# The middle unit's low parts on GpSimd in the power iterations of a graph network

## The edit

`AT = 2` names the middle one (0 to 4) of a tile's five units. Its subtraction is no longer issued on VectorE but on GpSimd, with the same operands, once `high` has been raised for that unit; it raises a semaphore of its own, `low_p`, once a tile, and `low` counts four a tile. TensorE's sum and VectorE's next weighing into the same `gw` unit wait for the one that belongs to the unit.

```diff
@@ -2115,6 +2115,7 @@
                 F, GW = (D, 2 * D + 2) if first else (2 * D, 2 * D)
                 SU = 10
                 NS = SC // SU
+                AT = 2
                 with ExitStack() as ctx:
                     ot = sb(name + "_ot", [T, 2, 2, SC * T], F8, ctx)
                     gw = sb(name + "_gw", [T, NS, SU, GW], F32, ctx)
@@ -2125,12 +2126,19 @@
                     sem = lambda n: take_sem(ctx, f"{name}_{n}")
                     targets_in = [sem(f"targets_in{i}") for i in range(2)]
                     sources_in = [sem(f"sources_in{i}") for i in range(2)]
-                    gathered, weighted, high, low, widened, summed, first_half, added = map(
-                        sem, ["gathered", "weighted", "high", "low", "widened", "summed", "first_half", "added"])
+                    gathered, weighted, high, low, low_p, widened, summed, first_half, added = map(
+                        sem, ["gathered", "weighted", "high", "low", "low_p", "widened", "summed", "first_half", "added"])
                     block = ctx.enter_context(nc.Block())
 
                     def unit(eng, sem, t, n, i, off=1):
                         after(eng, sem, t, 2 * NS, NS * n + i + off, eng is not nc.vector)
+
+                    def lowered(eng, t, n, i, back=0):
+                        apart = eng is not nc.vector
+                        if i == AT:
+                            after(eng, low_p, t, 2, n + 1 - back, apart)
+                        else:
+                            after(eng, low, t, 2 * (NS - 1), (NS - 1) * (n - back) + i - (i > AT) + 1, apart)
 
                     @block.sync
                     def _(sp):
@@ -2161,7 +2169,7 @@
 
                         def total(t, n, i):
                             unit(pe, widened, t, n, i)
-                            unit(pe, low, t, n, i)
+                            lowered(pe, t, n, i)
                             if i == 0:
                                 after(pe, added, t, 2, n - 1, True)
                             for j in range(SU):
@@ -2176,7 +2184,7 @@
                         def weigh(t, n, i):
                             b = (NS * n + i) % 2
                             unit(dve, gathered, t, n, i)
-                            unit(dve, low, t, n, i, 1 - NS)
+                            lowered(dve, t, n, i, 1)
                             g, o = gps[:, b, 0:SU, 0:F], gw[:, i, :, :]
                             w = weights[:, bass.ds(t * 2 + n, 1), SU * i:SU * i + SU, :].rearrange("p a c h -> p (a c) h")
                             if first:
@@ -2186,6 +2194,8 @@
                             nc.vector.tensor_tensor(heads, g, w.unsqueeze(3).to_broadcast([T, SU, H, D]), ALU.mult).then_inc(weighted, 1)
 
                         def lowest(t, n, i):
+                            if i == AT:
+                                return
                             b = (NS * n + i) % 2
                             unit(dve, high, t, n, i)
                             nc.vector.tensor_tensor(halves[:, b, :, 1, :], gw[:, i, :, :], halves[:, b, :, 0, :].bitcast(F32),
@@ -2216,6 +2226,16 @@
                             unit(act, summed, t, n, i, -1)
                             nc.scalar.activation(halves[:, b, :, 0, :], gw[:, i, :, :], ACT.Copy).then_inc(high, 1)
                         skewed(act, NS, [(0, highest), (0, widen)])
+
+                    @block.gpsimd
+                    def _(pool):
+                        def lowest(t, n, i):
+                            if i == AT:
+                                b = (NS * n + i) % 2
+                                unit(pool, high, t, n, i)
+                                nc.gpsimd.tensor_tensor(halves[:, b, :, 1, :], gw[:, i, :, :], halves[:, b, :, 0, :].bitcast(F32),
+                                                        ALU.subtract).then_inc(low_p, 1)
+                        skewed(pool, NS, [(0, lowest)])
 
             def attention(name, l, pick_src, pick_dst, w_edge, rest2):
```

## What the kernel has to compute

```python
def _segment_softmax(scores, seg, num_segments):
    m = jax.ops.segment_max(scores, seg, num_segments=num_segments)
    e = jnp.exp(scores - m[seg])
    z = jax.ops.segment_sum(e, seg, num_segments=num_segments)
    return e / z[seg]
...
for l in range(L_LAYERS):                       # 2 layers
    x = ent
    h = _layernorm(x, ln_gamma[l], ln_beta[l])
    s_h = _node_scores(h, W_h[l], att_h[l])
    s_t = _node_scores(h, W_t[l], att_t[l])
    s_r = _node_scores(relation_embed, W_r[l], att_r[l])
    scores = jax.nn.leaky_relu(s_h[src] + s_t[dst] + s_r[edge_type])
    w = _segment_softmax(scores, src, n)
    A = (1.0 - ALPHA) * w
    Z = jnp.broadcast_to(h[:, None, :], (n, HEADS, DIM))
    aZ0 = ALPHA * h[:, None, :]
    for _ in range(POW_ITER):                   # 3 power iterations
        msg = A[:, :, None] * Z[dst]
        Z = jax.ops.segment_sum(msg, src, num_segments=n) + aZ0
    conv = Z.reshape(n, HEADS * DIM) @ W_o[l]
    ent = conv + x
return ent
```

## Baseline

| | before |
| --- | --- |
| median of 3 runs | 4806.59 us (4804.35 to 4813.03) |
| profiled execution, its own time | 4809.53 us |
| span of the profiled execution | 4807.8 us |
| mean granted TensorE clock | 0.839 |
| TensorE matmul busy | 3641.0 us (76%) |
| VectorE busy | 3795.1 us (79%) |
| ScalarE busy | 2948.4 us (61%) |
| GpSimd busy | 157.8 us (3%) |
| VectorE weighing (line 2186), 750 times | 1115.0 us |
| VectorE low parts (line 2191), 750 times | 1117.9 us |
| TensorE idle before its sum, ended by the low part | 117.3 us |

### Its profile

How to read it: one execution, slowest core, us unless ns; L and a number is a source line. 1 busy time by engine, 2 the same in 40 slices (tenths; PEclk the granted TensorE clock), 3 DMA queues, 4 the chain that set the end, 5 groups by cost and what they waited for, 6 DMA issues and landing times. The chain is left out here.

```text
span 4807.8 us, 140245 instructions
## 1 busy us (share of the span) xinstructions
PE 3641.0 (76%) x56405; PEld 3267.6 (68%) x56406; DVE 3795.1 (79%) x4337; ACT 2948.4 (61%) x2795; POOL 157.8 (3%) x113
## 2 busy tenths in 40 slices
PE   1667777777758747688699979954778869998994
PEld 0556666666635427677599979942767759997994
DVE  4999877777721235799899989953579989999995
ACT  0999805777720023588588868832358858876883
POOL 0323300000000000000000000000000000000000
PEclk9766658999987755799899989965579989998996
DMA  1111183333344229433233223302943323323330
GB/s 37 45 62 53 40 304 123 136 136 136 136 172 144 89 85 325 178 106 108 81 110 111 94 103 110 115 14 93 328 169 109 109 77 115 110 88 110 109 113 17
DMA packets 115348, 565.07 MB, mean 118 GB/s; under 512 B 21346, under 2 KB 22370, under 8 KB 111964
## 3 DMA queue, kind: packets, MB, share of 16 engines
q1 hardware_dynamic: 104364, 501.02, 29.4%
q10 hardware_dynamic: 10800, 61.44, 3.1%
HBM read 479.37 MB, written 83.05 MB: 117 GB/s over the span
## 5 line engine op out<-in xcount | busy, mean ns | idle before, releaser
L2157 PE MATMUL f_l_spread_gps<-f__parts,f_l_spread_ot 128*128 128x128 bf16 (+1 forms) x22500 | 1193.8, 212 | 170.1 <-DMA f_l_spread_ot<-onehots 136.6
L2217 ACT ACTIVATE f_l_spread_halves<-f_l_spread_gw 128x1280 fp32r<-128x1280 f32 (+1 forms) x750 | 958.0, 1277 | 552.2 <-PE f_l_spread_aps L2168 331.2
L2157 PEld LDWEIGHTS f_l_spread_gps<-f__parts,f_l_spread_ot 128*128 128x128 fp8e4 x22500 | 1086.5, 98 | 235.9 <-DMA f_l_spread_ot<-onehots 137.8
L2168 PE MATMUL f_l_spread_aps<-f_l_spread_halves,f_l_spread_wide 128*128 128x256 f32 (+1 forms) x7500 | 1075.2, 290 | 118.2 <-DVE f_l_spread_halves L2191 117.3
L2186 DVE TENSOR_TENSOR f_l_spread_gw<-f_l_spread_gps,f__w_edge 128x1280 f32<-128x1280 f32 x750 | 1115.0, 1487 | 38.7 <-PE f_l_spread_gps L2157 38.1
L2191 DVE TENSOR_TENSOR f_l_spread_halves<-f_l_spread_gw,f_l_spread_halves 128x1280 fp32r<-128x1280 f32 (+1 forms) x750 | 1117.9, 1491 | 1.9 <-ACT f_l_spread_halves L2217 1.7
L2168 PEld LDWEIGHTS f_l_spread_aps<-f_l_spread_halves,f_l_spread_wide 128*128 128x128 f32 x7500 | 941.8, 189 | 143.5 <-issue 134.6
L2210 ACT ACTIVATE f_l_spread_wide<-f_l_spread_ot 128x1280 fp32r<-128x1280 fp8e4 x750 | 943.1, 1257 | 0.0
L953 ACT ACTIVATE f_out<-f_psT 128x1024 fp8e4<-128x1024 f32 (+1 forms) x350 | 325.3, 938 | 253.6 <-PE f_psT L894 246.2
L856 DVE TENSOR_TENSOR f_out<-iotab,f_lows 128x1024 fp8e4<-128x1024 bf16 (+1 forms) x350 | 371.2, 1103 | 6.1 <-DVE f_lows L850 6.0
L642 ACT ACTIVATE arranged<-sent 128x3600 bf16<-128x3600 bf16 x25 | 228.9, 9158 | 90.5 <-DVE sent L497 90.5
(11 more groups left out here) (269 smaller groups left out, 3916.4 us busy)
## 6 DMA issues: line engine op xcount, KB each, us to landing
f_l_spread_ot<-onehots SPq DMA_DIRECT2D x300, 800.0 KB, 4.3
onehots<-f_out ACTq DMA_DIRECT2D x75, 800.0 KB
f_ids<-f_id_dram SPq DMA_DIRECT2D x25, 1600.0 KB, 8.0
f_near_count<-edge_counts SPq DMA_DIRECT2D x50, 800.0 KB, 4.3
f_l_otd<-onehots SPq DMA_DIRECT2D x50, 800.0 KB
f_l_ots<-onehots SPq DMA_DIRECT2D x50, 800.0 KB, 6.8
f_l_os<-onehots SPq DMA_DIRECT2D x50, 800.0 KB, 7.3
attr<-in_edge_attr SPq DMA_DIRECT2D x24, 1024.0 KB, 5.1
```

The source lines that it names most:

```text
L2157: last = nc.tensor.matmul(gps[:, (NS * n + i) % 2, j, 0:F], ot[:, n, 0, c * T:(c + 1) * T], table[:, c // BCH, part, :], start=(part == 0) ...
L2168: last = nc.tensor.matmul(aps[:, n, 0:2 * GW], wide[:, (NS * n + i) % 2, j, :], halves[:, (NS * n + i) % 2, j, :, :].rearrange("p k w -> p ...
L2217: nc.scalar.activation(halves[:, b, :, 0, :], gw[:, i, :, :], ACT.Copy).then_inc(high, 1)
```

## Forecast, written ahead of the run

TensorE was taken to set the pace in later iterations, VectorE in first ones; +35 us and -43 us sum to -8 us, from 4807 to 4799 us, range 4770 to 4850.

## Measured

Change in run time: +0.82%.

| | before | after |
| --- | --- | --- |
| median | 4807.13 us (4 runs, 4804.35 to 4813.03) | 4846.75 us (4 runs, 4843.76 to 4851.54) |
| ratio | 1 | 1.0082, 95% interval 1.0064 to 1.0099 |
| span of the profiled execution | 4807.8 us | 4849.8 us |

The change makes the kernel 0.8% slower. Lines have moved in the changed kernel: TensorE's gather is line 2165, its sum 2176, the small copy of the weights' two columns on VectorE 2191, the weighing 2194, VectorE's low part 2201, the two operations that keep a tile's sum 2208 and 2210, ScalarE's high part 2227, and GpSimd's low part 2236.

The account below looks back on a forecast made before the run.

Parts of the forecast that it names:

- the first iterations: First power iteration of each layer, 50 tiles: VectorE sets the pace, 0.85 us a tile kept of 1.40, -43 us.
- the six iterations: Three power iterations of each of two layers, 25 tiles each: the only stretches where the change was said to act.
- late high part: First iterations: GpSimd's unit summed about 0.4 us later, so the high part two units on delays VectorE 0.5 us.
- The later iterations: Later two power iterations of each layer, 100 tiles: TensorE sets the pace and stalls 0.3 to 0.4 us a tile, +35 us.
- the path from the high part to the sum: Later iterations: ScalarE's high-part start to TensorE's sum start, 4.33 us before; with GpSimd's estimated 3.2 us it becomes 4.7.
- The strongest way to the other side: GpSimd needs 3.6 us a unit: TensorE stalls 0.75 us in 100 tiles, first iterations keep 0.5 us; 4857 us.

## Looking back

### Why the prediction missed

The prediction said 4799 us (4770 to 4850), rather faster. It was 4846.75 us, 0.8% slower. That lies inside the range, but only by luck: neither of the two largest effects, the place of the code and a held VectorE copy, was in the sum.

**Two steps failed. The prediction put nothing for the place of the code, which is the main cause of the time that was added (27.3 of 42.0 us), and it counted a gain of 43 us in the first iterations that a held copy on VectorE took away.** The second is the larger error of the sum (38 us), and it decides the sign: with idle instructions that put the later code back in step with the fetched blocks, and nothing else, the kernel took 4828.81 us and stayed slower than the old one's 4809.08; with only the copy issued ahead of GpSimd's subtraction it took 4790.54 us and was faster.

**Code placement: 0 us forecast, +27.3 us measured.** The prediction counted only the six iterations. Of the 42.0 us between the two profiled spans, 27.3 lie between the iterations of the two layers, in code that the diff doesn't touch but for one tile. TensorE's program grew by 30 instructions ahead of it, and the loop of the second attention, 4 tiles x 200 matmuls x 2 = 1600 instructions and some waits a round, began to be fetched anew in every second round: 35 fetches for 17 in that stretch, and on average 33.9 us a round for 27.83. With 30 long-satisfied waits added to the old kernel and nothing else, the stretch grew from 398.7 to 423.4 us, with the same 18 more fetches, and the kernel took 4829.88 us beside 4809.08. With 226 more instructions in the changed kernel, so that the loop lay 256 further than in the old one, the stretch fell back from 426.1 to 401.7 us. The loop of the first layer's attention, the same code ahead of all that the change adds, never showed it. The Trainium skill, page "Advanced Engine Details and Errata", section "ISA Cache", gives a line of 16 KB, 256 instructions, and 128 KB for TensorE; the fetches of 16384 bytes here agree with the line. Its page "Runtime: NRT & Kernel Launch", section "Instruction fetch mechanics", says that a taken branch whose target isn't in the current window of two pages (blocks of 16 KB) must wait for a fetch. A loop that slows by the place of its start agrees with such a wait, but the window of two pages doesn't hold for this loop: in the old kernel rounds of over 1600 instructions ran with no fetch at all, and the measurement decides. Why this start is bad and the old one good, to the instruction, and why the fetches come in every second round, no run here shows.

**The first iterations: -43 us forecast, -5 us measured.** VectorE sets their pace, and taking a subtraction of 1.40 us off it was to leave 0.85 us a tile. The mechanism was right and was cancelled by one that the prediction overlooked. A VectorE copy of 20 elements ran into GpSimd's subtraction once a tile: it took up to 1.55 us for 0.17, and in all 50 tiles it ended 33 to 44 ns after GpSimd did. 68 us of VectorE's time went there. With that copy issued before GpSimd's unit, a tile took 13.97 us instead of 15.06 (15.12 in the old kernel), and the kernel took 4790.54 us, faster than the old one's 4809.08, even with the badly placed loop still in it. The Trainium skill, page "SBUF — State Buffer", section "SBUF: two separate sides", says that VectorE's operations in a two-port mode, or with two SBUF inputs, and GpSimd's take one shared pair of ports in turn, each for a whole instruction. The held copy agrees. The weighings (VectorE's multiplications by the edge weights), with one input in PSUM, weren't held, which agrees too. Whether the copy runs in such a mode no run here shows by itself. The gain that was forecast was there to be had: of the 1.40 us a tile 1.15 stayed once the copy was free, for 0.85 forecast. The forecast wait of VectorE for a late high part, 0.5 us, was some 0.2 us.

**The later iterations: +35 us forecast, +17.4 us measured.** The step was that the path from the high part to the sum grows past TensorE's own pace, and it was right: the sum of GpSimd's unit starts 3.10 us after the last instead of 2.92, and a tile takes 14.80 us for 14.62. The term was too large because of GpSimd's duration. It was scaled in proportion from 1293 ns for 512 elements to 3.2 us for 1280, and it took 2.94. Of a path of 4.33 us that had been just hidden, 4.50 us now show. Why the time doesn't grow in proportion no run here shows; a fixed part of each instruction would do it, but 1300 elements in the first iterations took only 2.73 us.

**The strongest way to the other side was named wrongly.** The prediction gave 4857 us for a GpSimd operation of 3.6 us. The time came near to it, but GpSimd was faster than scaled, not slower. The maximum of 3366 ns for 512 elements, which it read as a risk of a slow GpSimd, was a clue to what did happen. In the old kernel's trace 7 of those 98 GpSimd operations began while VectorE ran a 128x4096 bf16 operation with two inputs in SBUF. They took 2.87 to 3.37 us, and every one of them ended 1.14 to 1.18 us after the VectorE operation did, so there VectorE held up GpSimd. It should have led to the question of which VectorE operation meets GpSimd's, and in which iterations.

The rest of the difference, +3.1 us ahead of the first iteration, is within what that part moves between executions: it ends between 2004.4 and 2010.0 us in the five profiled executions.

### What to carry to other kernels

Before moving an operation to GpSimd, list every VectorE instruction that will be in flight while it runs. A tiny one can be held until GpSimd's operation ends, and it shows as a long duration, not as idle time: compare minimum, median and maximum of small operations. Move it out of GpSimd's window and the same change can turn from a loss into a gain. And cut both timelines at marks in the code before explaining a difference: if a stretch that the diff doesn't touch has changed, compare the instruction fetches in it, and try the old kernel with as many idle instructions as the change adds, since a long loop can fall out of step with the fetched blocks. The two mends, the copy moved and the code put back, weren't run together.

### What was not expected of the hardware

- Thirty instructions in TensorE's program, none of them in the stretch concerned, made a stretch of 398.7 us 24.6 us longer. In the changed kernel, where it was 27.3 us longer, 226 more instructions took 24.3 us back.
- A VectorE operation of 0.17 us can take 1.55 us beside a GpSimd operation, while larger ones with an input in PSUM keep their 1.48 us. The other way round, a GpSimd operation of 1.29 us took up to 3.37 us beside a VectorE operation with two inputs in SBUF.
- GpSimd took 2.94 us for 1280 elements in rows of 128 and 2.73 us for 1300 elements in rows of 130, so the larger one is the faster. The rows differ, and so do the iterations that they run in. Why is open.
